# Last attention of a four-layer block: side products, rough score products and divisors put in other key-tile steps

### Which function is being tuned?

```python
q = (zn @ Wq).reshape(b, Nz, H, Dh)          # H = 8 heads, Dh = 64
kv_in = jnp.concatenate([xn, zn], axis=1)    # 1024 + 64 rows for each of 2 batches
k, v = kv_in @ Wk, kv_in @ Wv
alphas = jax.nn.softmax(jnp.einsum('bhqd,bhfd->bhqf', q * Dh ** -0.5, k), axis=-1)
out = jnp.einsum('bhqf,bhfd->bhqd', alphas, v) @ Wout
x = x + jnp.tanh(g_xattn[3]) * out
```

### Which lines change?

Three tables are altered, and no operation is added or left out. The three pieces of the key (even G) or value product (odd G) go to j = 2, 4, 6 where they were at 2, 4, 5; output products in blocks 8 and 9 go to j = 5 and 7, where they were at 6 and 7. The 17 rough tiles were two for each of j = 0 to 7 (and one at j = 8); now j = 3 and j = 6 have three, the others up to 5 two, and j = 7 none. The four reciprocals of the divisors come at j = 4 (one) and j = 5 (three), in every block but the last, where they were spread over j = 3 to 6 in odd blocks and j = 5 to 7 in even ones.

```diff
@@ side3 @@
-            if j in (2, 4, 5) and n + 1 < 8:
-                return ("v" if G % 2 else "k", n + 1, (2, 4, 5).index(j))
-            if 6 <= j <= 7 and G in (8, 9, 15):
-                return ("o", G - 1 if G == 15 else G - 2, j - 6)
+            if j in (2, 4, 6) and n + 1 < 8:
+                return ("v" if G % 2 else "k", n + 1, (2, 4, 6).index(j))
+            if G in (8, 9) and j in (5, 7):
+                return ("o", G - 2, j // 7)
+            if G == 15 and j in (6, 7):
+                return ("o", 14, j - 6)
             if j == 8 and G + 1 < 16:
                 return ("m", G + 1, 0)
@@ rough_step3 @@
-            return [0] if j == 8 else [2 * j + 1, 2 * j + 2]
+            return {0: (1, 2), 1: (3, 4), 2: (5, 6), 3: (7, 8, 9), 4: (10, 11), 5: (12, 13), 6: (14, 15, 16)}.get(j, ())
@@ quarters3 @@
             if G == 15:
                 return [0, 1] if j == 3 else [2, 3] if j == 4 else []
-            if G % 2:
-                return [j - 3] if 3 <= j <= 6 else []
-            return [0] if j == 5 else [1, 2] if j == 6 else [3] if j == 7 else []
+            return [0] if j == 4 else [1, 2, 3] if j == 5 else []
```

### Where does the old version spend its time?

One profiled execution on the slowest core, in us unless ns is written; L12 is line 12 of the kernel. 1 busy time (PEld: TensorE's weight loads), 2 busy tenths in 40 slices (PEclk: granted clock), 3 DMA queues, 4 the chain that ended last, 5 costly groups with the idle time before them and its releaser, 6 DMA issues.

```text
span 2013.7 us, 25742 instructions
## 1 busy us (share of the span) xinstructions
PE 1721.2 (85%) x8990; PEld 1079.1 (54%) x8990; DVE 1145.5 (57%) x2206; ACT 902.6 (45%) x1430; POOL 859.5 (43%) x810
## 2 busy tenths in 40 slices
PE   5945999959867898856998888899999999997998
PEld 3435999937644222253554466555555655554664
DVE  4752555478795677751222598556665566644335
ACT  2312544323378877621222465455555355431363
POOL 2152122224496555421001465466666566763206
PEclk9767999979976999987999897799999999997999
DMA  9522332020000000061111200000000000012354
GB/s 363 196 93 68 123 105 106 27 97 1 21 1 1 4 6 6 9 272 45 36 36 51 70 1 1 32 1 0 1 1 0 1 1 0 1 42 83 126 155 134
DMA packets 62741, 116.75 MB, mean 58 GB/s; under 512 B 8239, under 2 KB 51491, under 8 KB 60056
## 3 DMA queue, kind: packets, MB, share of 16 engines
q1 hardware_dynamic: 54552, 94.92, 13.6%
q0 software_dynamic: 8064, 20.19, 3.1%
HBM read 71.22 MB, written 44.89 MB: 58 GB/s over the span
## 4 chain that ended last, share of the span: by engine, by line
PE 67%; DVE 12%; POOL 8%; ACT 5%; issue 5%; DMA 2%; SPq 0%; POOLq 0%; ACTq 0%; DVEq 0%
PE psum L151 62%; POOL arena L1784 3%; ACT arena L1574 2%; POOL arena L850 2%; DVE arena L2318 2%; DVE rounded L2256 1%; POOL xb L1037 1%; DVE arena L156 1%; DVE arena L172 1%; DVE arena L2390 1%; POOL arena L1793 1%; PE psum L667 1%; DVE arena L1909 1%; DVE arena L1162 1%; DVE arena L2325 1%
## 5 line engine op out<-in xcount | busy, mean ns | idle before, releaser
L151 PE MATMUL psum<-arena 128*128 (+19 forms) x4981 | 1150.4, 464 | 140.7 <-DVE arena L1693 20.7
L151 PEld LDWEIGHTS psum<-arena 128*128 128x128 f32 (+5 forms) x4981 | 563.4, 166 | 624.6 <-issue 379.4
L151 PE MATMUL psum<-rounded 128*128 128x270 f32 (+6 forms) x2688 | 476.3, 332 | 4.0 <-DVE rounded L898 1.2
L151 PEld LDWEIGHTS psum<-rounded 128*128 128x128 f32 (+3 forms) x2688 | 376.0, 185 | 88.3 <-issue 36.0
L2418 POOL TENSOR_TENSOR arena<-arena 128x1024 f32<-128x1024 f32 (+1 forms) x112 | 265.5, 2371 | 135.4 <-ACT arena L2368 131.6
L2318 DVE TENSOR_REDUCE arena<-psum 128x1 f32<-128x512 f32 x256 | 163.3, 681 | 99.1 <-PE psum L151 97.5
L2368 ACT ACTIVATE arena<-psum 128x1024 f32<-128x1024 f32 x144 | 147.3, 1024 | 154.7 <-PE psum L151 154.1
L1574 ACT ACTIVATE arena<-psum,arena 128x1024 f32<-128x1024 f32 (+1 forms) x192 | 156.3, 909 | 47.9 <-PE psum L151 47.8
L850 POOL DMA_INDIRECT arena<-yb,arena x48 | 45.9, 957 | 249.0 <-DMA yb<-arena 235.5
L1800 POOL TENSOR_TENSOR arena<-arena 128x256 f32<-128x256 f32 x128 | 95.5, 769 | 118.4 <-ACT arena L1574 117.6
L1190 POOL DMA_INDIRECT yt<-arena x40 | 39.8, 996 | 183.3 <-DVE arena L1153 177.8
(11 more groups left out here) (273 smaller groups left out, 2012.8 us busy)
## 6 DMA issues: line engine op xcount, KB each, us to landing
arena<-in_w SPq DMA_DIRECT2D x8, 2048.0 KB, 8.9
arena<-xb SPq DMA_DIRECT2D x70, 128.0 KB, 2.2
yb<-arena SPq DMA_DIRECT2D x70, 128.0 KB, 1.7
arena<-in_w1u SPq DMA_DIRECT2D x4, 2048.0 KB, 15.2
xb<-arena SPq DMA_DIRECT2D x3, 2048.0 KB, 16.1
xb<-arena SPq DMA_DIRECT2D x2, 2064.0 KB, 32.0
arena<-xb SPq DMA_DIRECT2D x8, 516.0 KB
yt<-arena SPq DMA_DIRECT2D x2, 2048.0 KB, 16.1
```

Source lines behind the costliest of these rows:

```text
L151: return e.matmul(o, l, r, start=start, stop=stop, skip_group_check=True)
```

### How long did it take before?

| what | value |
|---|---|
| median of 3 runs | 2012.52 us (2011.2 to 2019.1) |
| profiled execution | 2016.27 us, span 2013.7 us |
| PE busy | 1721.2 us, 85% |
| DVE busy | 1145.5 us, 57% |
| ACT busy | 902.6 us, 45% |
| POOL busy | 859.5 us, 43% |
| mean granted TensorE clock | 0.918 |
| last attention's blocks | about 1285 to 1780 us of the span |
| one stretch of 32 us there, mean of 15 | PE 30.40, DVE 19.32, ACT 16.34, POOL 19.99 us busy |

### What happened to the run time?

The kernel now needs 0.95% more time.

The changed kernel takes 2033.24 us (median of 10 runs, 2031.4 to 2035.87) where the kernel before took 2013.06 us beside it (median of 10): ratio 1.0095, interval 1.0084 to 1.0107. The change costs about 1%.

What follows compares the result with a forecast made beforehand. TensorE sets the pace in the last attention, busy about 30.4 of every 32 us at full clock. Losses of 17.5 (key), 9.8 (value) and 1.4, less 8.6 of maxima waits, give +20; less 2, +18: 2030 us, range 2016 to 2040.

Steps and rivals of the forecast that it cites:

- three rough products in a row on two PSUM banks: Fourth and seventh tile: the third product waits for the first's reduction, 0.7 us idle TensorE each, nearer 1.1 at key blocks' seventh.
- the three reciprocals: Seventh tile of key blocks: small key product's low parts come first on VectorE, behind three reciprocals of 0.95 us; nearer 1.1 us.
- way to the other side: Scheduled gaps absorb the third rough product, the 8.6 us and key waits go: near 2002 us; chance of faster 0.08.
- The key wait: 0.73 us ahead of the third key product: looks removable but stays, as a rough product waits about 0.65 us later still.
- the wait of the turned maxima: Transposed maxima no longer wait, since rough products end one tile earlier: 9 waits, 8.6 us taken away.
- the wider spacing of the output products: The two blocks with output products in their side slots get about 2 us back.

### Why was the prediction right on the loss, and where its terms missed?

The forecast was 2030 us, 18 us slower; measured were 2033.24, 20.2 us slower. Blocks are named by their side products: key blocks are those with even G up to 12, value blocks those with odd G up to 13, and a regular one has no output products (these are in 8 and 9).

**The main cause: three rough products in a row on two PSUM banks.** The forecast said that the third must wait for the first one's reduction, 0.7 us of idle TensorE twice in each block. It holds, a little smaller: 0.55 us idle at the fourth tile, and at the seventh 0.55 in value blocks and 1.02 in key blocks (forecast 1.1). The 0.47 us more in key blocks are the low parts of the small key product (0.48 us), as forecast; the three reciprocals that the forecast named as well had no part in it, since they end 2.12 us before those low parts begin. A product of 512 columns takes TensorE 0.28 us and its reduction takes VectorE 0.65, so two per tile hide behind the scores, and a third right behind them can't. Waits of matmuls for reductions grew from 0.7 to 31.4 us. A regular value block, where nothing else of the change costs, grew from 30.4 to 31.7 us (forecast +1.4, measured +1.3). With this table alone changed, the kernel took 2029.8 us against 2015.4; with the whole change but this table, 2019.9 against 2015.3; and with the first of three reductions cut to 128 columns (maxima over fewer scores), the idle time fell from 0.55 to 0.16 us and regular blocks by 0.8. The forecast's way to the other side, that gaps on TensorE take up the third product and the waits go (near 2002 us, where its own credits, 8.6 and seven times 0.73 off 2012.5, make 1999), did not come: the third product still stood idle for 0.55 us.

**The key wait was not removed but moved and doubled, as forecast.** The forecast said that this wait looks removable but stays. Before, the third key product stood idle 0.73 us for the low parts of the second. A tile later it no longer waits, but the next rough product does, for a reduction queued behind those low parts: 1.46 us, in the place of 0.73 (forecast: 0.65 longer). With the side slots alone moved the regular key blocks took 33.6 us at full clock against 32.5. With VectorE's order turned as well, reductions ahead of low parts, they took 31.75, and the kernel 2007.6 us against 2015.3. So it is the order on VectorE that made the moved product a loss. The turned order without the moved product was not run.

**A missed term: the clock.** The forecast took the granted clock for full throughout. In the changed kernel it falls to its lower level in some key blocks, for about 3 us, 1 to 2 us behind the wait of 1.46 us: 0.57 from 1720 to 1724 us after a wait that ended at 1719.55, against 1.00 around it. Blocks 4 and 12 took 35.5 us where others of their kind took 33.9, so 1.6 us each. In the traces with that wait, low stretches followed it in 2 of 6 regular key blocks (changed kernel), 4 of 6 (side slots alone), 3 of 6 (all but the rough table) and 2 of 6 (short reductions); in those without it, such a stretch stands inside none of 6 in each of four kernels, the kernel before among them. This is one trace of each kernel; that of the side slots alone is of the longest of its ten executions. Between the traces before and after the clock comes out even: the two stretches in blocks 4 and 12 stand against one of twice the length in block 9 of the kernel before, so the clock explains those two blocks and not the 2 us between forecast and measurement. The Trainium skill, TensorE: Matmul & The Clock Gate, section "A second HAM failure mode: psum-queue depth-cycling", tells of a bf16 kernel in which TensorE idles shortly between groups of matmuls as it cycles through PSUM banks, often enough that its clock swings between the two levels. These traces, of 32-bit products, agree as far as a low level (0.57) soon behind a short wait for a bank goes. Length alone does not decide it: with the rough tiles' table alone, two waits of 2.15 and 2.16 us were followed by none. Why one such wait is followed by a low stretch and the next isn't, no run here shows.

**A credit too large, with the wrong reason.** The forecast booked 8.6 us for the wait of the turned maxima, and gave as the reason that the rough products end a tile earlier. It fell to 3.0 us, 5.6 less. And the earlier end was only one of two ways: with the reciprocals alone moved, rough products in place, it fell to 3.1 us too. In even blocks the last reciprocal (0.95 us) stood between the last reductions and the maxima; at the end of odd blocks, where it did not, there was no such wait, but for block 9. Either move takes it away, so the rough table's own cost was not needed for it. The 3.0 us that stay are the turning ahead of the first block (1.36 us, which none of the three tables reaches) and those behind blocks 8 and 9 (0.84 us each).

**Blocks 8 and 9.** The forecast gave them 2 us less from the wider spacing of the output products. The pair went from 80.8 to 81.2 us, but the kernel before had a long low stretch of the clock in block 9 (0.51 and 0.64 between 1580 and 1588 us, behind a wait of 1.30 us of the turned maxima), about 3.2 us by the 1.6 us of one of half the length (an estimate). So at full clock it went from about 77.6 to 81.2, and the forecast missed a loss here: the third products at the seventh tile waited 1.53 and 1.33 us, where regular blocks have 1.02 and 0.55. In block 8 VectorE first went through output work and three reciprocals, and began those reductions at 1580.85. The spacing itself gave about 0.8 us and not 2: with the reciprocals moved and the rough products in place the pair took 77.2 us with the old side slots and 76.4 with the new ones, both at full clock.

The reciprocals as bunched (one at the fifth tile, three at the sixth) were no loss in all: alone they made the kernel 2009.3 us against 2015.4. In block 11 they cost 0.8 us, alone (31.2 us against 30.4) as in the changed kernel (32.55 against the 31.7 of other value blocks). A normalization there, right behind the three reciprocals, takes 1.32 us, and at most 0.44 in the kernel before, and the third product behind it waited 1.36 us and not 0.55. In the three kernels looked at for it (the changed one, the reciprocals alone, all but the rough table) it ends about 0.15 us behind a sum on GpSimd, at 1691.84 against 1691.69 in the changed kernel; whether that sum held it up, no run tests. The parts add to +14.4 + 8.2 - 6.1 = +16.5 us against the +20.2 of all together. They share one gain: the 5 to 6 us of the turned maxima's wait go with the rough table alone (8.6 to 2.8 us) and with the reciprocals alone (to 3.1), and can go only once in the whole, which by itself is more than the difference. In the other direction, regular key blocks took 32.55 us with side slots and reciprocals moved together where the parts would add to 33.1. Some of the rest fits the seventh tile of key blocks, where the third product waits 0.55 us with the rough table alone and 1.02 with the small key product's low parts there too; more was not taken apart.

### What carries over to other kernels?

Producers and consumers in a ring of two buffers can run at most two ahead: before a third product is put into a step, set the consumer's time (0.65 us here) against the producer's (0.28), and look at what stands ahead of the consumer in its own order. A wait moved off one instruction lands on the next that needs the same engine; it went away only when the urgent work (the reductions that free a bank) was put ahead of the work that nothing waits for yet (the low parts). And try the parts of a schedule change apart: here one part was a loss of 14 us, one a gain of 6, and one a loss or a gain by the order on another engine.

### What did the runs show of the hardware?

In 11 of 24 cases a wait of 1.46 us on TensorE in a regular key block was followed by a stretch at the lower clock, with about 1.6 us lost each time. Five more low stretches followed waits of the turned maxima: of 1.30 us in the kernel before, of 0.97 and 1.28 us with the side slots alone moved, and of 1.29 and 0.97 us with the side slots moved and the reductions put first. Yet two waits of 2.15 and 2.16 us, with the rough tiles' table alone, were followed by none. So a wait of a microsecond in a dense stage can come with a loss of more than its own length; which of them will, the runs don't tell.

A maximum over 128 columns takes 0.29 us on VectorE, worked out from 1.58 us for one short and two full ones where two full ones take 1.29; a full one of 512 columns takes 0.65. So a quarter of the columns cost almost half the time.
